# AdaLN block with attention and eight experts: lead, norms, turned sums and the order of layers in a visit rearranged

## Chip, core and metric

One core of a Trainium2 chip runs the whole program. The metric is device time in microseconds. Engines are named TensorE (PE), VectorE (DVE), ScalarE (ACT), GpSimd (POOL) and SyncE (SP), which here only issues transfers.

## What is computed

Two sequences of 1024 tokens and 128 features go through a block with modulation: layer norm, 16-head attention (head size 8), a gated residual, a second layer norm, and eight experts of three layers, of which the two with the largest router probability count for a token. The program runs all eight on every token and weighs them. Cut to what matters:

```python
x = L0_attn_qkv                                       # (2, 1024, 128)
mod = (_silu(L0_c) @ L0_wmod).reshape(2, 6, 1, -1)    # sa, ca, ga, sb, cb, gb
h = _layernorm(x) * (1 + ca) + sa
x = x + ga * attention(h, w_in, b_in, w_out, b_out)   # softmax(q k / sqrt 8) v, 16 heads
h = _layernorm(x) * (1 + cb) + sb
probs = softmax(h @ gate_w.T + gate_b); cw = the two largest of probs, 0 elsewhere
for e in range(8):
    t = relu(h @ w1[e] + b1[e]); t = relu(t @ w2[e] + b2[e])
    out = out + cw[..., e:e+1] * (t @ w3[e] + b3[e])
x = x + gb * out
```

## The kernel before

The program is written engine by engine; semaphores order the engines among each other, and each engine does its own list in the order in which it is written. Nothing is scheduled by a planner. The 2048 tokens stand in four groups of 512 (groups 0 and 1 are the first sequence, "early", 2 and 3 the second, "late").

**Lead** (to about 47 us). The first norm, the modulation, q, k and v, and the first 18 pairs of score rows (`row_scores`), of which VectorE takes the maximum over tiles of 128 x 1024 (`max_tile`, L875). Projections of the late groups, their norms (`normal_rows`, ScalarE L685), the products of b2 with w3 (`bias_products`, L1247) and others stand among the score rows. `keep_busy` (L1119) multiplies the identity with itself. `b1T` and `b2T` are read with one element per descriptor.

**Attention** (to about 357 us). Per step TensorE makes a pair of score rows for the maximum, scores by key (`key_scores`, L1219), and attends with the exponentials (`attend`, L1233); `attend_places` says after which cluster an attend stands. In the last turns (from `TAIL` on) the first sequence's normalisation, output projection, second norm (`ln_norm`, VectorE L868), router (`gate`) and the first layer of visit 0 stand among the key scores.

**Visits**. A visit v is one expert on one sequence (16 in all), in two halves j of 512 tokens. In a half of visit s TensorE's order is: `first_layer(s+1, j)` (three matmuls, L1314), `second_layer(s, j)` (L1326), `last_layer(s-2, j)` (L1340, from visit 8 on L1345). ScalarE's `hidden1` gives h1 twice (L765, L766); VectorE's `split_h1` subtracts the rounded half (L937), which the second layer needs; `weigh` (L947 or L953) multiplies h2 by the router's weight; from visit 8 on `upper_half` (ScalarE) and `lower_half` (VectorE) split h2 for the last layer. Below ASIDE, ScalarE takes h2 out of PSUM (`hidden2`), from ASIDE on VectorE's `weigh` does. Among the visits stand the late groups' output projection (`residual`), norm, transposes (`xn_transposes`), router (`route_logits`, `route_first`, `route_second`), and at the end `sums_out` (ScalarE, L797), `turn_back` (TensorE, L1363) and `add_back` (VectorE, L1051).

Weights of the router reach VectorE as rows by way of DRAM: `gate_columns` (ScalarE L785) takes them from PSUM, SP writes them out and reads them back broadcast. `gate_stack` (ScalarE L792) copies the same PSUM rows for the product with b3.

## Time and profile before

| | |
|---|---|
| runs | 455.41, 456.32, 459.35 us (median 456.32) |
| profiled execution | 455.94 us, its span 454.2 us |
| busy PE, PEld, DVE, ACT, POOL | 428.2, 177.0, 401.5, 357.1, 142.6 us |
| instructions | 9977 |
| mean granted TensorE clock | 0.981 |

The page shows busy times and slices of the span; the answers of the trace are asked for by stretch, by engine in order of time, and by line. A busy TensorE isn't at its peak, since matmuls overlap and their ends are modelled; idle time in brackets names what ended it. A TensorE row of "x14" for seven multiplies counts two passes each.

### The profile page before, as it was taken

To read this page: it belongs to the slowest core of one execution; us is meant where nothing else is said; L and a number is where in the kernel's file an instruction comes from. 1 tells how busy PE (TensorE), PEld (TensorE's weight loads), DVE (VectorE), ACT (ScalarE), POOL (GpSimd) and SP (SyncE) were. 2 spreads that over 40 slices of the span, in tenths; PEclk is the share of its full clock that TensorE was granted. 3 is DMA by queue.
4 is the path that set the end of the run, shared out by engine and by line. 5 is a ranking of instruction groups with operands and counts; after the bars stand their busy time and mean duration, and the time that the engine had idled before them with its cause. 6 is when DMAs were issued, how large, how long until landed. Compare 5 with 4: busy or idle time off the path is not lost. (4 is left out here: it accounts for less than half of the span.)

```text
span 454.2 us, 9977 instructions
## 1 busy us (share of the span) xinstructions
PE 428.2 (94%) x3686; PEld 177.0 (39%) x3686; DVE 401.5 (88%) x536; ACT 357.1 (79%) x556; POOL 142.6 (31%) x311
## 2 busy tenths in 40 slices
PE   8798999999999999999999999999999996999795
PEld 8444322222222222222222222222254564766583
DVE  5768999999999999999999999999965699687695
ACT  1754788989989899898998989999877774466773
POOL 5933686222343112221121211212125336700000
PEclk9959999999999999999999999999999998999999
DMA  7233002112021131221212112020000053305321
GB/s 204 30 45 55 3 12 34 24 23 37 13 36 23 26 38 26 36 35 25 35 27 37 23 24 36 15 37 6 6 7 6 7 176 124 107 12 210 108 93 46
DMA packets 22794, 21.21 MB, mean 47 GB/s; under 512 B 8332, under 2 KB 17610, under 8 KB 22746
## 3 DMA queue, kind: packets, MB, share of 16 engines
q1 hardware_dynamic: 19658, 19.43, 20.8%
q0 software_dynamic: 2528, 0.43, 0.7%
q10 hardware_dynamic: 560, 0.72, 0.5%
q8 instruction: 29, 0.48, 0.4%
q14 instruction: 19, 0.16, 0.1%
HBM read 11.77 MB, written 1.11 MB: 28 GB/s over the span
## 5 line engine op out<-in xcount | busy, mean ns | idle before, releaser
L875 DVE TENSOR_REDUCE tile_max<-ps 128x2 f32<-128x1024 f32 x256 | 296.3, 1216 | 11.2 <-PE ps L1201 11.1
L728 ACT ACTIVATE probs<-ps 128x1024 f32<-128x1024 f32 x341 | 264.9, 808 | 33.9 <-PE ps L1219 28.1
L1233 PE MATMUL ps<-probs,VS 128*9 128x256 f32 x2048 | 142.5, 381 | 0.0
L1219 PE MATMUL ps<-QS,KS 51*128 51x512 bf16 x512 | 134.8, 381 | 2.4 <-ACT probs L728 1.5
L1201 PE MATMUL ps<-KS,QS 48*128 48x512 bf16 x512 | 119.8, 390 | 7.7 <-DVE tile_max L875 2.2
L1233 PEld LDWEIGHTS ps<-probs,VS 128*9 128x9 f32 x2048 | 39.3, 89 | 77.1 <-issue 50.2
L468 POOL DMA_DIRECT2D QS<-max_rows x64 | 35.7, 560 | 84.1 <-ACT max_rows L703 84.1
L1219 PEld LDWEIGHTS ps<-QS,KS 51*128 51x128 bf16 x512 | 33.8, 93 | 67.9 <-issue 34.5
L1201 PEld LDWEIGHTS ps<-KS,QS 48*128 48x128 bf16 x512 | 25.5, 93 | 75.7 <-DVE tile_max L875 45.8
L458 POOL TENSOR_TENSOR max_parts<-neg_max,zeros 128x8 bf16<-128x8 f32 x32 | 6.3, 197 | 124.9 <-DVE neg_max L882 121.5
L765 ACT ACTIVATE h1T<-ps,b1T 128x512 f32<-128x512 f32 x32 | 21.9, 684 | 18.5 <-PE ps L1314 18.5
L937 DVE TENSOR_TENSOR h_parts<-h1T,h_parts 128x512 fp32r<-128x512 f32 x32 | 23.5, 736 | 5.3 <-ACT h_parts L766 5.3
L766 ACT ACTIVATE h_parts<-ps,b1T 128x512 fp32r<-128x512 f32 x32 | 21.7, 678 | 0.0
L1314 PE MATMUL ps<-x_parts,w_later 128*128 128x512 f32 x60 | 20.8, 455 | 0.0
L1326 PE MATMUL ps<-h_parts,w_later 128*128 128x512 f32 x60 | 17.8, 407 | 0.8 <-DVE h_parts L937 0.8
L953 DVE SCALAR_TENSOR_TENSOR h2T<-ps,b_neg,q_parts 128x512 f32<-128x512 f32 x12 | 9.0, 746 | 9.6 <-issue 4.4
L1345 PE MATMUL ps<-h_parts,w_parts 128*128 128x512 f32 x48 | 13.4, 397 | 0.4 <-DVE h_parts L959 0.4
L1314 PEld LDWEIGHTS ps<-x_parts,w_later 128*128 128x128 f32 x60 | 11.2, 192 | 5.5 <-issue 3.9
L1326 PEld LDWEIGHTS ps<-h_parts,w_later 128*128 128x128 f32 x60 | 11.5, 194 | 4.1 <-DVE h_parts L937 1.6
L1314 PE MATMUL ps<-x_parts,w_first 128*128 128x512 f32 x36 | 12.9, 466 | 0.0
L715 ACT COPY o_sb<-ps 128x256 f32<-128x256 f32 x32 | 11.6, 361 | 0.7 <-PE ps L1233 0.7
L1119 PE MATMUL ps<-ident 128*128 128x128 f32 x64 | 10.6, 339 | 1.6 <-POOL ident L426 1.6
(172 smaller groups left out, 393.3 us busy)
## 6 DMA issues: line engine op xcount, KB each, us to landing
q_parts<-cw_rows_dram SPq DMA_DIRECT2D x16, 512.0 KB, 3.7
attnT<-o_sb SPq DMA_DIRECT2D x126, 8.0 KB
KS<-k_parts SPq DMA_DIRECT2D x30, 48.0 KB
QS<-q_parts SPq DMA_DIRECT2D x30, 48.0 KB
x_sb<-in_L_attn_qkv_dram SPq DMA_DIRECT2D x4, 256.0 KB, 5.2
QS<-max_rows POOLq DMA_DIRECT2D x64, 3.0 KB, 2.0
w<-in_L_ffn_w_dram SPq DMA_DIRECT2D x16, 64.0 KB, 2.0
sums<-o_sb SPq DMA_DIRECT2D x63, 2.0 KB
```

The source lines that it names most:

```text
L468: nc.gpsimd.dma_start(QS[row:row + PARTS, slot, half * HALF:(half + 1) * HALF], max_rows[a * PARTS * CH:(a + 1) * PARTS * CH, u % 4, :]).t ...
L728: nc.scalar.activation(probs[:, first % NH:first % NH + wide, :], ps[:, bank:bank + wide, :], ACT.Exp, scale=SCALE).then_inc(probs_rdy, wide)
L765: nc.scalar.activation(h1T[:, at], ps[:, j, :], ACT.Relu, bias=b1T[:, e:e + 1])
L766: nc.scalar.activation(h1_parts[:, 0, at], ps[:, j, :], ACT.Relu, bias=b1T[:, e:e + 1]).then_inc(h1_rdy, 1)
L875: nc.vector.tensor_reduce(tile_max[:, (i // KT) % 4, i % KT, :], ps[:, bank:bank + 2, :], AX.X, ALU.max).then_inc(tile_done, 1)
L937: nc.vector.tensor_tensor(h1_parts[:, 1, at], h1T[:, at], h1_parts[:, 0, at].bitcast(f32), ALU.subtract).then_inc(h1_split, 1)
L1201: ins = mm(ps[:, SMAX0 + 2 * (i % 2) + a, :], QS[r:r + R0, slot, at:at + P], KS[r:r + R0, slot, keys * HALF:(keys + 1) * HALF], start=True ...
L1219: mm(ps[:, ST0 + h % 3, :], KS[r:r + ROWS, slot, kt * P:(kt + 1) * P], QS[r:r + ROWS, slot, half * HALF:(half + 1) * HALF], start=True, st ...
L1233: ins = mm(ps[c * 32:c * 32 + D + 1, AV, 0:QW], VS[:, 2 * n + a, kt, 0:D + 1], probs[:, (2 * i + a) % NH, q * QW:(q + 1) * QW], start=(kt ...
L1314: ins = mm(ps[:, j, :], w12_parts(e, wp, 0), x_parts[:, sp, cols(g)], start=(n == 0), stop=(n == 2))
L1326: ins = mm(ps[:, 2 + j, :], w12_parts(v % NX, wp, 1), h1_parts[:, sp, tokens(v, j)], start=(n == 0), stop=(n == 2))
L1345: ins = mm(ps[:, 4 + g, :], w3_parts[:, e, wp, :], part(v, j), start=False, stop=(e == NX - 1 and n == 2))
```

## The change

**Lead.** `keep_busy` ahead of the score rows makes 12 multiplies, not 7, and a new one makes 3 (in bank AV) after the first two key scores. b1 and b2 are read as 16 contiguous rows, turned by one transpose at score row 12 and copied by ScalarE; POOL's `bias_columns` waits for that. `bias_products` move from score rows 15 and 16 to 16 and 17. The four loads of b3 are issued after the stacks and the first weights. The first attend stands at place 5.

**End of attention.** `xn_transposes` and `gate` of groups 0 and 1 are cut in two halves with key scores or attends between. ScalarE's `hidden1` of visit 0 stands in the last turns, ahead of the last attention output.

**Visits.** In each half the second layer comes first, then the next visit's first layer. ASIDE is 2. The late groups' second norm is ScalarE's `normal_rows`, with shifts from POOL (`shift_of`), no longer VectorE's; their transposes stand after (2, 1) and (4, 0), their gate products after (4, 1). `route_logits` of the second sequence moves from the end of visit 4 to the middle of visit 5. `gate_columns` copies 32 rows, and `gate_stack` is POOL's, from SBUF. `turn_back` and `add_back` of groups 0 and 1 stand one and two visits later.

```diff
-        ASIDE = 3
+        ASIDE = 2
-            places, waiting, since = {}, [], 0
+            places, waiting, since = {5: [0]}, [], 0
...
-            sp.dma_start(b2T[:, :, None], b2.rearrange("n (d u) -> d n u", u=1), allow_slow_non_contiguous=True).then_inc(b12_in, 16)
-            sp.dma_start(b1T[:, :, None], b1.rearrange("n (d u) -> d n u", u=1), allow_slow_non_contiguous=True).then_inc(b12_in, 16)
+            sp.dma_start(b12_rows[0:NX, :], b1).then_inc(b12_in, 16)
+            sp.dma_start(b12_rows[NX:2 * NX, :], b2).then_inc(b12_in, 16)
...
             def bias_columns():
-                pool.wait_ge(b12_in, 32)
+                pool.wait_ge(b12_rdy, 1)
...
+            def gate_stack(b):
+                pool.wait_ge(cwT_rdy, GB * (b + 1))
+                if b > 0:
+                    pool.wait_ge(h3_mm, 2)
+                for j in range(GB):
+                    ins = nc.gpsimd.tensor_scalar(cw_parts[:, j, :], cwT[:, cols(b * GB + j)], 0.0, None, ALU.add)
+                ins.then_inc(cw_split, 1)
+            def shift_of(g):
+                at = slice((g - GB) * GT, (g - GB + 1) * GT)
+                link(nc.gpsimd.tensor_scalar(mean_rstd[:, at], mv[:, tiles(g), 0], -1.0, None, ALU.mult))
+                pool.wait_ge(ln_rstd, G + g + 1)
+                nc.gpsimd.tensor_tensor(mean_rstd[:, at], mean_rstd[:, at], rstd[:, tiles(g)], ALU.mult).then_inc(shift_rdy, 1)
+            gate_stack(0)
             split_weights(3)
             rstd_of(GB, G)
+            shift_of(GB)
             split_weights(4)
             rstd_of(GB + 1, G)
+            shift_of(GB + 1)
...
+            gate_stack(1)
...
                 ended(j, (0,))
+                if j == TAIL + 5:
+                    act.wait_ge(b12_rdy, 1)
+                    hidden1(0, 0)
...
                 ended(j, (3, 4))
+                if j == TAIL + 5:
+                    hidden1(0, 1)
...
-            hidden1(0, 0)
             gate_columns(0)
-            hidden1(0, 1)
-            gate_stack(0)
             for s in range(VISITS):
                 if s + 1 < VISITS:
                     hidden1(s + 1, 0)
+                if s == 3:
+                    normal_rows(GB + 1, x2, G)
                 other_layer(s, 0)
+                if s == 4:
+                    modulate(GB + 1, G, free_bank(GB + 1), 3, 4)
...
                 other_layer(s, 1)
+                if s == 1:
+                    normal_rows(GB, x2, G)
...
-            keep_busy(7)
+            keep_busy(12)
...
+                if i == 12:
+                    pe.wait_ge(q_hi, G)
+                    pe.wait_ge(b12_in, 32)
+                    tr(B12, b12_rows[:, :], ident[0:2 * NX, 0:2 * NX]).then_inc(b12_mm, 1)
-                if i in (15, 16):
-                    bias_products((i - 15) * NX // 2)
+                if i in (16, 17):
+                    bias_products((i - 16) * NX // 2)
...
                 for j in range(2):
+                    if s < VISITS:
+                        second_layer(s, j)
                     if s + 1 < VISITS:
                         first_layer(s + 1, j)
-                    if s < VISITS:
-                        second_layer(s, j)
                     if s >= BEHIND:
                         last_layer(s - BEHIND, j)
...
-                    if (s, j) == (NX + BEHIND + 1, 1):
-                        turn_back(0)
-                        turn_back(1)
+                    if (s, j) in ((NX + BEHIND + 2, 1), (NX + BEHIND + 3, 1)):
+                        turn_back(s - NX - BEHIND - 2)
```

The end of the lead on TensorE, before: `KS,QS` are score rows, `b_diag` the products of b2, `QS,KS` key scores.

```order
L1201 MATMUL ps<-KS,QS 128x512 x2
L1247 MATMUL ps<-w_sb,b_diag 32x128 x4
L1201 MATMUL ps<-KS,QS 128x512 x2
L1247 MATMUL ps<-w_sb,b_diag 32x128 x4
L1201 MATMUL ps<-KS,QS 128x512 x2
L1219 MATMUL ps<-QS,KS 128x512 x3
L1201 MATMUL ps<-KS,QS 128x512 x2
```

And the same place after the change:

```order
L1219 MATMUL ps<-KS,QS 128x512 x4
L1264 MATMUL ps<-w_sb,b_diag 32x128 x4
L1219 MATMUL ps<-KS,QS 128x512 x2
L1264 MATMUL ps<-w_sb,b_diag 32x128 x4
L1237 MATMUL ps<-QS,KS 128x512 x2
L1136 MATMUL ps<-ident 128x128 x3
L1237 MATMUL ps<-QS,KS 128x512
L1219 MATMUL ps<-KS,QS 128x512 x2
```

Both products stand one row pair later, the second right ahead of the key scores, and three multiplies of the identity stand behind the first two key scores.

TensorE in visits 2 to 4 before, from one transpose of normalised rows (`ident,xn`) to the next: `x_parts` is a first layer, `h_parts` a second, `h2T` or `k_parts` with `w_sb` a last.

```order
L1138 MATMUL ps<-ident,xn 128x128 x4
L1314 MATMUL ps<-x_parts,w_later 128x512 x3
L1326 MATMUL ps<-h_parts,w_first 128x512 x3
L1337 MATMUL ps<-cw_parts,b_stack 128x512
L1340 MATMUL ps<-h2T,w_sb 128x512
L1314 MATMUL ps<-x_parts,w_later 128x512 x3
L1326 MATMUL ps<-h_parts,w_later 128x512 x3
L1340 MATMUL ps<-h2T,w_sb 128x512
L1138 MATMUL ps<-ident,xn 128x128 x4
```

The same after the change:

```order
L1155 MATMUL ps<-ident,xn 128x128 x4
L1348 MATMUL ps<-h_parts,w_later 128x512 x3
L1336 MATMUL ps<-x_parts,w_later 128x512 x3
L1362 MATMUL ps<-h2T,w_sb 128x512
L1348 MATMUL ps<-h_parts,w_later 128x512 x3
L1336 MATMUL ps<-x_parts,w_later 128x512 x3
L1362 MATMUL ps<-h2T,w_sb 128x512
L1348 MATMUL ps<-h_parts,w_later 128x512 x3
L1336 MATMUL ps<-x_parts,w_later 128x512 x3
L1362 MATMUL ps<-k_parts,w_sb 128x512
L1155 MATMUL ps<-ident,xn 128x128 x4
```

The second layer leads each half, and there are three halves between the two transposes instead of two.

VectorE in visits 4 and 5 before: `h2T<-ps` is a weighing, `h_parts` a split, `logits` and `r` the router.

```order
L953 SCALAR_TENSOR_TENSOR h2T<-ps,b_neg,q_parts 128x512
L937 TENSOR_TENSOR h_parts<-h1T,h_parts 128x512
L1017 TENSOR_TENSOR logits<-ps,gate_b_bc 128x64
L1018 TENSOR_REDUCE r<-logits 128x8
L1019 TENSOR_TENSOR r_a<-logits,r 128x64
L953 SCALAR_TENSOR_TENSOR h2T<-ps,b_neg,q_parts 128x512
L937 TENSOR_TENSOR h_parts<-h1T,h_parts 128x512
L953 SCALAR_TENSOR_TENSOR h2T<-ps,b_neg,q_parts 128x512
L937 TENSOR_TENSOR h_parts<-h1T,h_parts 128x512
L1031 TENSOR_REDUCE r<-pr 128x8
```

The same after the change:

```order
L975 SCALAR_TENSOR_TENSOR h2T<-ps,b_neg,q_parts 128x512
L959 TENSOR_TENSOR h_parts<-h1T,h_parts 128x512
L975 SCALAR_TENSOR_TENSOR h2T<-ps,b_neg,q_parts 128x512
L959 TENSOR_TENSOR h_parts<-h1T,h_parts 128x512
L1039 TENSOR_TENSOR logits<-ps,gate_b_bc 128x64
L1040 TENSOR_REDUCE r<-logits 128x8
L1041 TENSOR_TENSOR r_a<-logits,r 128x64
L975 SCALAR_TENSOR_TENSOR h2T<-ps,b_neg,q_parts 128x512
L959 TENSOR_TENSOR h_parts<-h1T,h_parts 128x512
L1053 TENSOR_REDUCE r<-pr 128x8
```

The three operations on the logits stand one weighing and one split later, so that one pair is left between them and the rest of the router, not two.

## Rows read from the trace of the kernel before

**Rows 1.** The page's slices of the span: TensorE's granted clock in tenths.

```profile
PEclk9959999999999999999999999999999998999999
```

**Rows 2.** Stretches: length; busy us (instructions) per engine; granted clock; DMA share; GB/s.

```profile
21.00:21.25 0.25, 0.25 (x4) 0.00 (x0) 0.02 (x1) 0.25 (x2) 0.25 (x2) 0.69 0.34 95
34.75:35.00 0.25, 0.25 (x2) 0.00 (x0) 0.22 (x2) 0.00 (x0) 0.00 (x0) 1.00 0.45 49
60.00:340.00 280.00, 273.29 (x2856) 80.75 (x2853) 271.96 (x271) 252.12 (x371) 77.35 (x212) 1.00 0.19 26
382.00:387.00 5.00, 5.00 (x16) 3.35 (x17) 5.00 (x6) 1.93 (x3) 2.83 (x4) 0.66 0.29 110
```

**Rows 3.** Timeline of the lead, TensorE: start us, us, engine line operation [idle before].

```profile
16.90 1.73 PE L1119 MATMUL ps<-ident 128*128 128x128 f32 x14
20.80 0.79 PE L1201 MATMUL ps<-KS,QS 48*128 48x512 bf16 x4 [2.17 <-DMA KS<-k_parts]
...
35.20 0.39 PE L1201 MATMUL ps<-KS,QS 48*128 48x512 bf16 x2
...
36.58 0.39 PE L1201 MATMUL ps<-KS,QS 48*128 48x512 bf16 x2
...
45.72 1.06 PE L1247 MATMUL ps<-w_sb,b_diag 128*32 128x128 f32 x8
...
47.17 0.59 PE L1219 MATMUL ps<-QS,KS 51*128 51x512 bf16 x3
```

**Rows 4.** Timeline of the lead, VectorE.

```profile
21.23 3.49 DVE L875 TENSOR_REDUCE tile_max<-ps 128x2 f32<-128x1024 f32 x3 [1.00 <-PE ps L1201]
...
46.23 5.74 DVE L875 TENSOR_REDUCE tile_max<-ps 128x2 f32<-128x1024 f32 x5
```

**Rows 5.** Timeline of the visits, VectorE.

```profile
342.03 1.08 DVE L868 TENSOR_SCALAR xn<-x_sb,mv,rstd 128x128 f32<-128x128 f32 x4
...
359.99 1.04 DVE L937 TENSOR_TENSOR h_parts<-h1T,h_parts 128x512 fp32r<-128x512 f32 x1
...
378.14 3.71 DVE L868 TENSOR_SCALAR xn<-x_sb,mv,rstd 128x128 f32<-128x128 f32 x4 [1.00 <-issue]
...
399.69 0.75 DVE L953 SCALAR_TENSOR_TENSOR k_parts<-ps,b_neg,q_parts 128x512 f32<-128x512 f32 x1
...
403.67 0.75 DVE L953 SCALAR_TENSOR_TENSOR k_parts<-ps,b_neg,q_parts 128x512 f32<-128x512 f32 x1
...
446.18 0.75 DVE L953 SCALAR_TENSOR_TENSOR k_parts<-ps,b_neg,q_parts 128x512 f32<-128x512 f32 x1
```

**Rows 6.** Timeline of the visits, TensorE.

```profile
381.90 0.66 PE L1138 MATMUL ps<-ident,xn 128*128 128x128 f32 x4 [3.45 <-DVE xn L868]
...
393.26 0.85 PE L1326 MATMUL ps<-h_parts,w_later 128*128 128x512 f32 x3
...
405.39 0.84 PE L1326 MATMUL ps<-h_parts,w_later 128*128 128x512 f32 x3
...
428.27 1.32 PE L1363 MATMUL ps<-ident,hT 128*128 128x128 f32 x8 [2.44 <-ACT hT L797]
429.35 0.95 PE L1314 MATMUL ps<-x_parts,w_later 128*128 128x512 f32 x3
```

**Rows 7.** Timeline of ScalarE: one of the lead, two of the visits.

```profile
23.35 1.63 ACT L685 ACTIVATE xn<-x_sb,mean_rstd,rstd 128x128 f32<-128x128 f32 x4
...
427.44 1.44 ACT L797 ACTIVATE hT<-ps,zeros,gb_cols 128x512 f32<-128x512 f32 x2
430.33 0.69 ACT L765 ACTIVATE h1T<-ps,b1T 128x512 f32<-128x512 f32 x1 [1.45 <-PE ps L1314]
```

**Rows 8.** Groups by line: shapes, count | busy us, mean ns | idle before, releasers.

```profile
L937 DVE TENSOR_TENSOR h_parts<-h1T,h_parts 128x512 fp32r<-128x512 f32 x32 | 23.5, 736 | 5.3 <-ACT h_parts L766 5.3
...
L485 POOL TENSOR_SCALAR g_sgn<-g_sgn 128x256 f32<-128x256 f32 x1 | 0.9, 875 | 0.1
```

**Rows 9.** The chain that ended last, in order of time: start us, us, what.

```profile
431.67 0.68 PE ps L1314 x3
```

More of the change, by code:

```diff
@@ L379, in _ @@
                 raw_weights(v)
+            for k in range(4):
+                sp.dma_start(b3_rows[k * NX:(k + 1) * NX, :], b3).then_inc(b3_in, 16)
             for u in range(ROUNDS):
@@ L705, in _ @@
             rows_of_max(0)
-            for g in range(1, G):
-                v_by_heads(g)
+            v_by_heads(1)
+            v_by_heads(2)
+            act.wait_ge(b12_mm, 1)
+            nc.scalar.copy(b12T[:, :], B12).then_inc(b12_rdy, 1)
+            v_by_heads(3)
             act.wait_ge(b3_mm, 1)
@@ L1131, in _, with xn_transposes @@
             keep_busy(5)
-            def xn_transposes(g, done, bank):
+            def xn_transposes(g, done, bank, some=range(GT)):
                 pe.wait_ge(xn_rdy, done + g + 1)
@@ L1136, in xn_transposes @@
                     pe.wait_ge(hT_rdy, done + g - 1)
-                for t in range(GT):
+                for t in some:
                     ins = tr(ps[:, bank, t * P:(t + 1) * P], xn[:, g % 2, t, :], ident[:, :])
-                ins.then_inc(xnT_mm, 1)
+                if t == GT - 1:
+                    ins.then_inc(xnT_mm, 1)
             def project_qk(g, *which):
@@ L1296, in project_out, with gate @@
                 ins.then_inc(y_mm, 1)
-            def gate(g):
+            def gate(g, some=range(GT)):
                 pe.wait_ge(hT_rdy, G + g + 1)
-                for t in range(g * GT, (g + 1) * GT):
+                for t in (g * GT + n for n in some):
                     at = t % KT * NX
```

97 lines of the change are left out of this document (47 added, 50 removed).

## The prediction

> **What bounds the kernel now.** I read four views in this order. First the page's 40 slices: TensorE's clock stands at 5 tenths in the third slice, at 8 in the thirty-fourth, and at 9 or more in all others [rows 1]. By the order of the program there is a lead that ends at about 47 us, an attention phase to about 357 us, and 16 expert visits after it. Second the table by stretch: from 60 to 340 us VectorE is busy 272.0 of 280 us and TensorE 273.3 [rows 2]. Nothing in the change takes work out of that phase, so it only moves as a block: what the lead gains at its end, the end of the program gains. Third the timelines of the lead, fourth those of the visits. The profiled execution took 455.94 us (span 454.2), 0.4 below the median of 456.32; the sums are made against 455.94.
>
> In the **lead** TensorE's dummy multiplies end at 16.90 + 1.73 = 18.63, and the first score matmul waits for a transfer until 20.80, 2.17 us later [rows 3]. A third of a microsecond after work resumes the granted clock goes from 1.00 to 0.50 (2.4 to 1.2 GHz), and it is back only at 34.75 [rows 2]. VectorE reduces one score tile per 1.16 us when it isn't waiting (three in 3.49), starts at 21.23 and reaches tile 16 at 46.23 [rows 4].
>
> In the **visits** (F, S, L are the first, second and last layer's matmuls of a visit's half; W is VectorE's weighing, P its split of h1) two stops stand out. VectorE's four normalisations at 378.14 take 3.71 us where the same four took 1.08 at 342.03 [rows 5]; TensorE waits 3.45 us for them, and the five microseconds from 382 run at a mean clock of 0.66 [rows 2, 6]. At 428.27 TensorE waits 2.44 us for ScalarE's scaled sums, queued at 427.44 behind that visit's work [rows 6, 7].
>
> **The change, part by part.**
>
> *Lead, gain.* Five more dummy multiplies cost TensorE 5 x 0.25 us (1.73 for seven) and shorten the gap to 0.93 us; they end at 19.87, still ahead of the transfer, so they delay nothing. If the clock holds, the ceiling is VectorE: from 21.23, 16 tiles of 1.16, one join and one bias add (0.4 us together) put tile 16 at 40.2 instead of 46.23, 6.0 us. It won't get all of it: at full clock a row pair with its q or k projection takes 36.58 - 35.20 = 1.38 us [rows 3], 0.22 more than a tile, four times. I take 6.0 - 0.9 = **-5.1** (bounds 0 and -6.0).
>
> *Lead, given back.* The products of b2 move one row pair later. Two halves of 1.06 us stand between the last score rows [rows 3]; now the second half is the last thing ahead of ScalarE's copy, and the first key scores wait for that copy. I get them at about 47.95 instead of 47.17, then three dummy multiplies (0.74) ahead of the next row pair: VectorE misses 1.1 us. **+1.1** (bounds 0 and 2). The bias columns, now rows plus one 16-column transpose and a copy, come just in time: POOL has b2's diagonal some 0.5 us before its first use. SP waits for ScalarE's first projection anyway, so its shorter queue gains nothing, and the b3 rows, moved behind the stacks, fall into its wait for the first attention output: 0.
>
> *End of attention.* Transposes and gate products are cut in halves among key scores, the work is the same and TensorE is nearly without gaps there: 0 (bounds -0.5 and +0.5). Logits come 0.7 us later, but ScalarE's turn for their exponential is later still. hidden1 of visit 0 runs before the last output copy instead of behind it; the copy and so the gate transposes come 0.2 us later on TensorE, the two first splits are ready earlier, and from there I walked both orders: at the end of visit 2's halves TensorE stands at the same place within 0.1 us. What ScalarE saves (stacking, two hidden2 of visit 2) is not on the path: 0.
>
> *Visits 2 to 4.* Normalisation goes to ScalarE, where four take 1.63 us [rows 7]. Its inputs are POOL's: rstd was there when VectorE began at 378.14, and POOL adds two small operations, at most 0.88 each by the nearest row [rows 8], so ScalarE starts by 379.9 and is through by 381.5 at the latest. TensorE's transposes now stand two half visits later (2.25 us each: 393.26 to 405.39 are five and the gate transposes, 0.9): it wants them at 378.45 + 4.5 = 382.9. The wait of 3.45 us is gone, and with it the fall of the clock: 5.0 us at 0.66 lose 1.7. **-5.15** (bounds -4 and -5.5).
>
> *Visits 5 to 8.* Here I expect a loss. With S ahead of F, W starts about 0.95 after S, but P waits for F (0.7 later), the 0.98 from F to ScalarE (429.35 to 430.33) and two activations of 0.69 (1.27 with their overlap) [rows 6, 7], so it can't start before 2.96: VectorE, through with W at 1.65, stands 1.3 us in each half until it lags enough. And the second entry's logits move from visit 4's end into visit 5's middle, ahead of W; the exponential on ScalarE then holds the second hidden1 too. Visit 6 carries 2.7 us of routing on VectorE (from one W at 399.69 to the next at 403.67 are 4.0 us, 1.3 of them W and P), visit 5 eight of those small operations, 2.0 us [rows 5]. Before, the second S of visit 7 came at 405.39, 0.4 us after its split (403.67 and two operations): no wait [rows 6]. Walked from S of visit 5 at zero: its two splits end at 3.6 and 6.45, routing to 8.5, the next W and P to 9.75, so S of visit 7, due at 8.96, waits 0.9; then routing to 12.45, the gate transposes wait 0.4, the next S 0.45. With 0.3 for transfers that follow the routing: **+2.0** (bounds 0 and 3).
>
> *Turning back.* The transposes go one and two visits later, so TensorE no longer waits 2.44 us, nor the 0.4 behind it: **-2.8**. But the two scaled sums (1.44 us) still stand in ScalarE's queue [rows 7], hold that visit's hidden1, and VectorE is now close to the bound (six operations of 0.6 to 0.7 us a visit at their pitch, against six matmul groups of 0.68 on TensorE [rows 9]). My walk has its last W of 446.18 [rows 5] no earlier than before, measured from S of visit 5 [rows 6]: it comes out at 53.7, against 52.9 with F of visit 6 counted ahead of S (0.7). So **+0.9** of idle on VectorE on top.
>
> *Sum:* -5.1 + 1.1 - 5.15 + 2.0 - 2.8 + 0.9 = -9.05. 455.94 - 9.1 = **446.8 us**.
>
> *A row and a rule.* One split beside POOL's weight split took 1.04 us at 359.99, the mean of all 32 is 0.74 [rows 5, 8]: 0.3 for one meeting. POOL's new stacking puts two operations there, 512 elements each; 256 took 0.88 [rows 8], so some 1.75 each. The Trainium skill, "SBUF — State Buffer", section "Who interferes with whom" and the section on its two sides, says that VectorE and GpSimd share one port pair under an exclusive lock that is kept for a whole instruction, for operations with two SBUF inputs too. The stretched normalisations agree with it; by the one row the stacking costs 0.6, by the rule up to 3.5, which is the fourth rival below.
>
> **Rivals.**
> 1. *The clock falls anyway.* For it: the clock stayed low from 21.1 to 34.75 although the timeline shows TensorE hardly idle there, so this stretch doesn't bring it back. Against: TensorE idled 2.44 us before 428.27 without such a fall [rows 6]. Price: the 5.1 stays lost, 451.9.
> 2. *The late losses don't come.* VectorE lags once and then never holds TensorE: the 2.0 and most of 0.9 vanish: 444, and 442 if the lead gives its ceiling too.
> 3. *Slower.* S ahead of F takes 1.4 us of cover from each split. Between F and its S there remain 3.4 us, and F to split takes 2.97: 0.43 of slack. If P queues behind another W or lower half (0.6 to 0.75) each time, S waits in each of some 30 halves. From 0.3 us a half the gain of 9.1 is gone, from 0.46 it ends over 1% slower; at 0.5 it is 446.8 + 15 = 461.8.
> 4. *POOL holds VectorE.* Both stacking operations stand in front of splits that TensorE waits for: +3.5, 450.3.
>
> **How the numbers follow.** Forecast 0.50, rival 1 0.12, rival 2 0.20, rival 3 0.05, rival 4 0.13. The range reaches from rival 2 with the lead's ceiling to rival 1: 441 to 452. A measurement here tells about 1% (4.6 us) from no change. The forecast, rivals 2 and 4 end over 1% faster: 0.83, less 0.01 for the edge, 0.82; rival 1 falls on the edge, within 1%: 0.13; slower 0.05.
>
> **What would show it.** The lead: granted clock 1.00 from 20 to 40 us and tile 16 near 42.2. The bias products: first key scores 1 us after the last row pair, and VectorE idle there. Visits 2 to 4: no wait before the second normalised transposes, clock 1.00. Visits 5 to 7: TensorE waiting for P before S of visit 7 and for the routing before the gate transposes. The end: no wait at the turned sums, but VectorE waiting for hidden1 after them. I'm wrong in direction if TensorE waits for P before most S.

## The result and the profile after

| | before | changed |
|---|---|---|
| median of 20 executions | 456.65 us (454.69 to 459.35) | 453.33 us (449.13 to 457.21) |
| ratio | | 0.990, 95% interval 0.987 to 0.993 |
| busy DVE, ACT, POOL | 401.5, 357.1, 142.6 us | 398.1, 358.3, 149.9 us |

The change makes the kernel faster by 0.7 to 1.3%. Ratios here and below are taken over the executions within 1.5% of the fastest of their kernel, which leaves out the three slowest of the changed kernel's twenty (by the two medians the ratio is 0.993), and one execution of experiment e8 (566.28 us, mean clock 0.655) stands in no figure. The forecast was 446.8 us, with a range of 441 to 452, and the median lies above the range. The profiled execution of the changed kernel is the slowest of its twenty (457.21 us), so its sum is read stretch by stretch, not as a whole.

What sorts the twenty executions is the mean granted clock that stands beside each of them:

| mean granted clock | executions | time, us |
|---|---|---|
| 1.000 | 4 | 449.13 to 449.63 (mean 449.4) |
| 0.992 | 2 | 451.53, 451.70 |
| 0.988, 0.989 | 8 | 453.02 to 453.79 |
| 0.985 | 1 | 454.95 |
| 0.978 to 0.981 | 5 | 455.65 to 457.21 |

So the miss of 6.5 us has two parts: 2.6 us are missing even where the clock never falls, and another 3.9 where it falls as it most often does. In 17 executions of the kernel before that ran beside the first experiments the mean clock went from 0.970 to 0.985: it never held all the way there.

The page of the profile after, with the clock's slices to be laid beside [rows 1]:

```profile
span 455.5 us, 10018 instructions
...
PEclk9959999999999999999999999999998699999999
```

The old dip in the third slice is still there, the one in the thirty-fourth has gone, and a new one stands in the thirty-first and thirty-second. By stretch, with the columns of [rows 2]:

```profile
20.00:35.00 15.00, 13.03 (x41) 5.23 (x41) 9.69 (x9) 7.56 (x18) 7.79 (x12) 0.66 0.36 48
35.00:45.00 10.00, 8.45 (x49) 4.94 (x50) 9.14 (x10) 4.89 (x18) 3.89 (x10) 1.00 0.37 58
350.00:360.00 10.00, 10.00 (x51) 3.69 (x43) 5.76 (x23) 3.53 (x7) 0.68 (x1) 0.53 0.02 3
380.00:390.00 10.00, 10.00 (x41) 6.88 (x40) 8.42 (x17) 7.33 (x14) 8.35 (x11) 1.00 0.52 167
```

A clock of 1.00 is 2.4 GHz, 0.50 is 1.2. From 20 to 35 us it is at 0.66 in the mean (before, the same stretch had 0.54), from 350 to 360 at 0.53, and where the kernel before had lost it, around 382 us, it holds.

TensorE and VectorE in the lead, to be laid beside [rows 3, 4]:

```profile
16.46 2.84 PE L1136 MATMUL ps<-ident 128*128 128x128 f32 x24
21.45 0.61 PE L1219 MATMUL ps<-KS,QS 48*128 48x512 bf16 x4 [2.14 <-DMA KS<-k_parts]
```

```profile
15.04 0.69 DVE L918 TENSOR_TENSOR q_parts<-h2T,q_parts 128x512 bf16<-128x512 f32 x1
...
21.88 4.85 DVE L897 TENSOR_REDUCE tile_max<-ps 128x2 f32<-128x1024 f32 x4 [2.09 <-PE ps L1219]
...
45.64 2.35 DVE L897 TENSOR_REDUCE tile_max<-ps 128x2 f32<-128x1024 f32 x2
49.26 4.69 DVE L897 TENSOR_REDUCE tile_max<-ps 128x2 f32<-128x1024 f32 x4 [1.27 <-PE ps L1219]
```

The dummy multiplies took longer as planned (2.84 us), but the gap behind them is 2.14 us, no shorter than the 2.17 of before: TensorE came to them 0.44 us earlier, and the key rows landed 0.65 later. Tile 16 comes at 45.64, 0.6 ahead of before, and tile 18 waits 1.27 us.

TensorE in the visits, to be laid beside [rows 6], and VectorE's splits beside [rows 8]:

```profile
364.89 0.97 PE L1348 MATMUL ps<-h_parts,w_first 128*128 128x512 f32 x3
...
387.23 0.60 PE L1155 MATMUL ps<-ident,xn 128*128 128x128 f32 x4
...
391.85 0.94 PE L1348 MATMUL ps<-h_parts,w_later 128*128 128x512 f32 x3
...
399.76 0.98 PE L1348 MATMUL ps<-h_parts,w_later 128*128 128x512 f32 x3 [0.61 <-DVE h_parts L959]
...
403.06 0.98 PE L1348 MATMUL ps<-h_parts,w_later 128*128 128x512 f32 x3 [0.77 <-DVE h_parts L959]
...
405.79 1.05 PE L1376 MATMUL ps<-ident,cw 128*32 128x128 f32 x8 [0.20 <-DVE cw L1069]
...
414.32 0.96 PE L1348 MATMUL ps<-h_parts,w_first 128*128 128x512 f32 x3 [0.25 <-DVE h_parts L959]
...
432.58 0.60 PE L1385 MATMUL ps<-ident,hT 128*128 128x128 f32 x4
433.67 0.98 PE L1348 MATMUL ps<-h_parts,w_later 128*128 128x512 f32 x3 [0.49 <-DVE h_parts L959]
```

```profile
L959 DVE TENSOR_TENSOR h_parts<-h1T,h_parts 128x512 fp32r<-128x512 f32 x32 | 26.1, 818 | 13.7 <-ACT h_parts L767 13.7
```

The second layer of visit 9 in the kernel before:

```profile
412.27 0.96 PE L1326 MATMUL ps<-h_parts,w_first 128*128 128x512 f32 x3
```

The second transposes of normalised rows (387.23) and the turned sums (432.58) wait for nothing any more. From the second layer of visit 0 (364.89) to that of visit 5 (391.85) are 27.0 us, where it was 32.2 (361.08 to 393.26): 5.2 less, as forecast. But the second layers of visits 6 and 7 wait 0.61 and 0.77 us for a split, and from the second layer of visit 5 (391.85) to that of visit 9 (414.32) are 22.5 us, where it was 19.0 before (393.26 to 412.27) and 21.0 was forecast. The splits take 818 ns in the mean, not 736, and VectorE stands 13.7 us ahead of them, not 5.3.

### The profile page after: what moved, and what is told of

The parts are those of the page before. It is cut to its first block, busy times and chain, and to the rows that moved or that the text cites. A ratio compares the mean times of both kernels' runs of the same rounds, so it can differ in the third digit from the quotient of the medians.

```text
span 455.5 us, 10018 instructions
## 1 busy us (share of the span) xinstructions
PE 431.5 (95%) x3703; PEld 178.4 (39%) x3703; DVE 398.1 (87%) x528; ACT 358.3 (79%) x559; POOL 149.9 (33%) x319
## 4 chain that ended last, share of the span: by engine, by line
DVE 56%; PE 27%; POOL 5%; ACT 4%; issue 4%; DMA 3%; ACTq 0%; POOLq 0%; DVEq 0%
DVE tile_max L897 48%; PE ps L1251 6%; PE ps L1237 4%; PE ps L1219 3%; PE ps L1336 3%; PE ps L1348 3%; DVE h_parts L959 2%; PE ps L1362 2%; PE ps L1167 1%; PE ps L1176 1%; DVE h_parts L981 1%; ACT h_parts L767 1%; ACT h1T L766 1%; DVE neg_max L904 1%; POOL xg L547 1%
## 5 line engine op out<-in xcount | busy, mean ns | idle before, releaser
L1251 PE MATMUL ps<-probs,VS 128*9 128x256 f32 x2048 | 144.0, 384 | 0.0
L1237 PE MATMUL ps<-QS,KS 51*128 51x512 bf16 x512 | 136.3, 385 | 2.2 <-ACT probs L754 0.9
L959 DVE TENSOR_TENSOR h_parts<-h1T,h_parts 128x512 fp32r<-128x512 f32 x32 | 26.1, 818 | 13.7 <-ACT h_parts L767 13.7
L766 ACT ACTIVATE h1T<-ps,b12T 128x512 f32<-128x512 f32 x32 | 22.0, 687 | 15.4 <-PE ps L1336 15.4
L1348 PE MATMUL ps<-h_parts,w_later 128*128 128x512 f32 x60 | 19.5, 434 | 2.8 <-DVE h_parts L959 2.6
L767 ACT ACTIVATE h_parts<-ps,b12T 128x512 fp32r<-128x512 f32 x32 | 21.9, 684 | 0.0
L1336 PE MATMUL ps<-x_parts,w_later 128*128 128x512 f32 x60 | 17.0, 392 | 0.0
L1367 PE MATMUL ps<-h_parts,w_parts 128*128 128x512 f32 x48 | 13.4, 398 | 1.0 <-DVE h_parts L981 1.0
L1348 PE MATMUL ps<-h_parts,w_first 128*128 128x512 f32 x36 | 12.4, 452 | 0.7 <-DVE h_parts L959 0.7
L975 DVE SCALAR_TENSOR_TENSOR k_parts<-ps,b_neg,q_parts 128x512 f32<-128x512 f32 x16 | 11.9, 744 | 0.1
L1136 PEld LDWEIGHTS ps<-ident 128*128 128x128 f32 x80 | 11.3, 227 | 1.8 <-POOL ident L429 1.6
```

The lines of the kernel that those rows point to most:

```text
L766: nc.scalar.activation(h1T[:, at], ps[:, j, :], ACT.Relu, bias=b1T[:, e:e + 1])
L767: nc.scalar.activation(h1_parts[:, 0, at], ps[:, j, :], ACT.Relu, bias=b1T[:, e:e + 1]).then_inc(h1_rdy, 1)
L959: nc.vector.tensor_tensor(h1_parts[:, 1, at], h1T[:, at], h1_parts[:, 0, at].bitcast(f32), ALU.subtract).then_inc(h1_split, 1)
L1136: mm(ps[:, bank, 0:P], ident[:, :], ident[:, :], start=True, stop=True)
L1237: mm(ps[:, ST0 + h % 3, :], KS[r:r + ROWS, slot, kt * P:(kt + 1) * P], QS[r:r + ROWS, slot, half * HALF:(half + 1) * HALF], start=True, st ...
L1251: ins = mm(ps[c * 32:c * 32 + D + 1, AV, 0:QW], VS[:, 2 * n + a, kt, 0:D + 1], probs[:, (2 * i + a) % NH, q * QW:(q + 1) * QW], start=(kt ...
```

## The experiments

Each kernel is timed beside the kernel before; ratios are to it. There were four such groups (e1 to e4, e5 to e8, e9 to e12, e13 to e15), with medians of the kernel before from 456.4 to 457.5 us, so a difference of under 1 us between two groups needs the traces too. "Held" gives the executions with a mean granted clock of 0.999 or more, and their number. Each kernel has one profile.

| | median us (count) | ratio, interval | held |
|---|---|---|---|
| changed kernel | 453.33 (20) | 0.990, 0.987 to 0.993 | 449.1 to 449.6 (4) |
| e1 cover | 452.11 (6) | 0.989, 0.985 to 0.992 | 449.8, 450.2 (2) |
| e2 twelve | 456.07 (12) | 0.996, 0.993 to 0.999 | none |
| e3 memset | 452.80 (6) | 0.988, 0.984 to 0.992 | 449.3, 449.3 (2) |
| e4 cover, F first | 448.73 (6) | 0.984, 0.980 to 0.987 | 447.1, 448.3 (2) |
| e5 logits | 448.68 (5) | 0.982, 0.979 to 0.985 | none |
| e6 no busy | 447.70 (6) | 0.981, 0.978 to 0.984 | 446.8 to 447.0 (3) |
| e7 turn | 450.82 (6) | 0.987, 0.983 to 0.991 | 448.6, 449.0 (2) |
| e8 norm | 453.16 (5) | 0.991, 0.988 to 0.995 | none |
| e9 best | 446.46 (6) | 0.978, 0.975 to 0.982 | 446.1 to 446.9 (5) |
| e10 fill | 448.03 (6) | 0.982, 0.978 to 0.986 | 447.3 to 448.7 (4) |
| e11 whole | 446.08 (6) | 0.977, 0.974 to 0.980 | 445.8 to 446.1 (4) |
| e12 stack | 451.60 (6) | 0.989, 0.985 to 0.993 | 449.6 to 450.5 (3) |
| e13 early | 452.16 (12) | 0.991, 0.988 to 0.994 | 449.0 to 449.1 (3) |
| e14 best, early | 446.61 (6) | 0.979, 0.975 to 0.983 | 444.2, 444.5 (2) |
| e15 F first | 451.43 (6) | 0.986, 0.982 to 0.991 | 446.3 (1) |

### The lead: e1, e2, e3, e13

**e1**: the gap filled with multiplies.

```diff
-            keep_busy(12)
+            keep_busy(21)
```

> The changed kernel with 21 dummy multiplies ahead of the score rows instead of 12. Theory A (the lead's gain failed only because the last key transfer landed 0.65 us later and the gap stayed at 2.14 us): nine multiplies of 0.24 us close the gap, the clock stays at 1.00 from 20 to 40 us, tile 16 starts near 41, and the time is about 449.4 us, 3.9 under the changed kernel's median of 453.3. Rival B (the clock falls in the lead for another reason than this gap): a fall at 21 to 34 us as before and about 453. What is then missing to the predicted 446.8 (2 to 3 us) is not the lead's.

In its profile the clock stands at 1.00 from the first slice to the last. VectorE in the lead:

```profile
41.69 2.34 DVE L897 TENSOR_REDUCE tile_max<-ps 128x2 f32<-128x1024 f32 x2
45.31 4.70 DVE L897 TENSOR_REDUCE tile_max<-ps 128x2 f32<-128x1024 f32 x4 [1.27 <-PE ps L1219]
```

Tile 16 comes at 41.69, 4.5 us ahead of the kernel before, and the first output projection at 332.78 instead of 336.33: the lead is worth 3.55 us where the clock holds. In the changed kernel's profile, with the fall in the lead, the same projection starts at 336.69, 3.9 us later than in e1:

```profile
336.69 1.16 PE L1315 MATMUL ps<-w_out_g,attnT 128*128 128x128 f32 x8
```

```profile
332.78 1.16 PE L1315 MATMUL ps<-w_out_g,attnT 128*128 128x128 f32 x8
```

Yet the median moved by 1.2 us only: four of six executions still have a mean clock of 0.988 to 0.992. Theory A is right on this gap and wrong in taking it for the whole; the held executions (449.8, 450.2) are no faster than those of the changed kernel (449.4).

**e2**: the kernel before with 12 multiplies instead of 7, nothing else. 

> The kernel before with only the first dummy multiplies at 12 instead of 7. If the prediction's step holds by itself (transfer lands where it did, at 20.80, the gap becomes 0.93 us), the clock holds and the time is 456.6 - 4 to 5 = 452 us. If POOL's issue of the stacks is late here too, or the clock falls with a gap of 0.9 us, the time stays at 456.6.

The key rows landed at 21.37 here, the gap was 1.78 us, and in the profile the clock held from 20 to 35 us; then it fell elsewhere: 0.83 from 35 to 45, 0.89 from 45 to 60, 0.74 from 350 to 360, 0.83 from 380 to 390. Median 456.07, a gain of 0.1 to 0.7%. By the median the lead's part alone, without the rest of the change, brings next to nothing. Four of the twelve executions, at mean clocks of 0.989 to 0.992, took 452.0 to 452.8 us, the time expected for a lead at full clock; that the clock fell elsewhere in the others is seen in one profile only.

**e3**: the changed kernel with a memset on GpSimd behind its transfers.

```diff
-            nc.gpsimd.memset(VS[:, :, :, D:D + 1], 1.0).then_inc(stacks_set, 1)
             first_pair(pool, 1)
+            nc.gpsimd.memset(VS[:, :, :, D:D + 1], 1.0).then_inc(stacks_set, 1)
```

> The changed kernel with POOL's memset of the ones in VS (0.57 us) behind its part of the first stacks instead of ahead. Theory A2 (the landing of the last key rows is set by POOL's queue, which was held by a small operation that took 0.79 us instead of 0.27 beside VectorE): POOL's first issue starts 0.45 earlier, the first scores at about 21.0 instead of 21.45, gap 1.7 us; tile 0 0.45 us earlier. The time moves by 0 to -0.5 us if the clock falls all the same, and towards 449 if a gap of 1.7 us is short enough. Rival: SP's part lands last, and the first scores stay at 21.4.

GpSimd issued its first transfer at 16.42 all the same, and the scores started at 21.36. The memset had overlapped with the issue; it was not what held it. What does is seen in the changed kernel on GpSimd, beside VectorE's operation at 15.04 above:

```profile
15.05 0.79 POOL L447 TENSOR_SCALAR mean_rstd<-mv 128x8 f32<-128x8 f32 x1
...
16.50 0.76 POOL L295 DMA_DIRECT2D QS<-q_parts  x1
```

An operation on 128 x 8 numbers took 0.79 us; the same took 0.27 and 0.26 in the profiles of e2 and e15, where the small operation behind it took 0.69 and 0.56 instead. It ends at 15.84, 0.11 behind VectorE's subtraction of two arrays (15.04 + 0.69). The Trainium skill, "SBUF — State Buffer", section "SBUF: two separate sides", says that a GpSimd operation that reads SBUF and a VectorE operation with two inputs from SBUF exclude each other for a whole instruction; by that rule a small GpSimd operation that comes a hundredth of a microsecond too late pays for the whole of VectorE's, and the trace agrees here. In the kernel before, GpSimd's two operations were through just as VectorE's began, and its first transfer was issued at 15.83. The late landing isn't the change's doing: e2, whose GpSimd program is that of the kernel before, issued its first transfer at 16.42.

**e13**: both small operations and the memset behind the first six of GpSimd's transfers, all else as changed.

```diff
+            first_start(pool, 1)
             link(nc.gpsimd.tensor_scalar(mean_rstd[:, :], mv[:, GB * GT:, 0], -1.0, None, ALU.mult))
...
-            first_pair(pool, 1)
+            first_rest(pool, 1)
```

> The changed kernel with GpSimd's two shift operations and its memset of VS behind the first six of its stack transfers instead of ahead of them. Theory (those operations, one of which took 0.79 us beside VectorE, hold up the last key rows): GpSimd's first transfer is issued near 15.2 instead of 16.5, the first scores start at 20.2 to 20.6, when SP's part has landed, and the gap behind the 12 multiplies is 0.9 to 1.3 us, as predicted; the clock then holds from 20 to 35 us, and the median falls from 453.3 to 449 to 451. Rival (the landing is set elsewhere, by the sources or the transfers themselves): first scores at 21.4, time unchanged. Rival (the clock falls with a gap of 1 us too): first scores early, clock 0.66 from 20 to 35 us, time 0.5 to 1 us lower.

GpSimd, TensorE and VectorE in its profile:

```profile
14.78 0.78 POOL L295 DMA_DIRECT2D QS<-q_parts  x1
```

```profile
16.86 2.84 PE L1145 MATMUL ps<-ident 128*128 128x128 f32 x24
20.73 0.61 PE L1228 MATMUL ps<-KS,QS 48*128 48x512 bf16 x4 [1.03 <-DMA KS<-k_parts]
```

```profile
21.16 9.14 DVE L906 TENSOR_REDUCE tile_max<-ps 128x2 f32<-128x1024 f32 x8 [0.97 <-PE ps L1228]
...
41.01 2.35 DVE L906 TENSOR_REDUCE tile_max<-ps 128x2 f32<-128x1024 f32 x2
```

This is the lead as forecast: issue at 14.78, a gap of 1.03 us (0.93 forecast), the clock at 1.00 throughout, and tile 16 at 41.01, where 46.23 - 5.1 = 41.1 was the forecast. The median is 452.16 all the same, with a ratio that can't be told from the changed kernel's: 3 of 12 executions hold the clock, the others stand at 0.980 to 0.992. So the landing explains the gap, but a short gap alone doesn't move the median; where the other nine executions lost the clock, no profile shows.

Where the clock falls, by the profiles: with the gap filled (e1, e4 to e12, e14) it held from 20 to 35 us in all eleven, but in e7 it fell right behind (0.83 from 35 to 45). With 1.76 to 2.17 us left it fell there in four (before, changed, e3, e15) of five and held in e2. In e3 this is the only fall, and its profiled execution, 453.40 us at a mean clock of 0.989, is like the most frequent ones of the changed kernel: their 3.9 us over the held executions are what a fall in the lead alone costs. Which fall each of them had, no profile shows. The most frequent other place is the end of attention; here are the stretches of e5, whose gap was filled:

```profile
20.00:35.00 15.00, 13.52 (x69) 6.41 (x67) 13.01 (x13) 10.78 (x26) 9.50 (x18) 1.00 0.37 49
345.00:350.00 5.00, 5.00 (x40) 2.21 (x40) 1.37 (x7) 2.79 (x4) 1.63 (x2) 0.73 0.03 7
350.00:355.00 5.00, 5.00 (x20) 1.98 (x19) 4.38 (x17) 1.67 (x3) 0.00 (x0) 0.59 0.00 0
```

It fell right behind the gate products (8 columns each) at 344 to 347 us; the changed kernel, e2, e7, e8, e14 and e15 show the same between 345 and 360 us, and e1, e3, e4, e6, e9 to e13 don't.

### The order of the layers: e4, e15, and what else is in the visits

**e4**: e1, with the first layer ahead of the second again.

```diff
-                    if s < VISITS:
-                        second_layer(s, j)
                     if s + 1 < VISITS:
                         first_layer(s + 1, j)
+                    if s < VISITS:
+                        second_layer(s, j)
```

> The first kernel of this group (21 dummy multiplies) with the first layer ahead of the second again in each half visit, all else as changed. Theory A (the order in the half visit costs some 2 to 3.5 us in visits 5 to 8, since VectorE's splits lose the cover of a first layer): the second layer of visit 9 stands 19 to 20.5 us after that of visit 5, not 22.5, and the time is 1 to 3 us under the first kernel of this group. Rival C (the loss is the router's operations and POOL beside VectorE, whatever the order): no difference within 0.5 us. Rival D (the order gains by itself, by shorter waits of TensorE elsewhere): 1 us or more slower.

Median 3.4 us lower than e1, spans at full clock 445.0 against 447.9. TensorE, and the splits of e1 and of e4:

```profile
383.47 0.85 PE L1348 MATMUL ps<-h_parts,w_later 128*128 128x512 f32 x3
...
393.44 0.96 PE L1348 MATMUL ps<-h_parts,w_later 128*128 128x512 f32 x3 [0.78 <-DVE h_parts L959]
...
396.16 1.05 PE L1376 MATMUL ps<-ident,cw 128*32 128x128 f32 x8 [0.90 <-DVE cw L1069]
...
404.64 0.97 PE L1348 MATMUL ps<-h_parts,w_first 128*128 128x512 f32 x3
```

```profile
L959 DVE TENSOR_TENSOR h_parts<-h1T,h_parts 128x512 fp32r<-128x512 f32 x32 | 26.4, 827 | 13.4 <-ACT h_parts L767 13.4
```

```profile
L959 DVE TENSOR_TENSOR h_parts<-h1T,h_parts 128x512 fp32r<-128x512 f32 x32 | 23.7, 743 | 7.1 <-ACT h_parts L767 7.0
```

From the second layer of visit 5 to that of visit 9 it is now 21.2 us, not 22.4 as in e1. But the order costs all along: from visit 0's second layer to visit 5's 27.0 us in e1 and 26.0 here, and from visit 9's to the last 30.6 and 29.9. The last stretch holds one first layer more in e1 (0.7 us), which in e4 stands ahead of visit 0's second layer, where e4's stretch is 0.4 us longer. So the order is worth 1.0 + 1.2 + 0.4 = 2.6 us; the other 0.3 of the spans' 2.9 is the first scores' start, 21.15 here and 21.42 in e1. VectorE's wait ahead of the splits is halved (13.4 to 7.1), and the splits come out from beside GpSimd's weight splits (827 to 743 ns).

**e15**: the same edit alone in the changed kernel, without the longer cover.

> The changed kernel with only the order of the two layers in each half visit undone. Theory (the order costs 2.9 us whatever the lead's clock does, since all of it arises behind 357 us): median 453.3 - 2.9 = 450.4, and with the clock held throughout 446.5 to 447. Rival (the gain seen with the longer cover came from the clock): under 1 us.

Where the clock held it took 446.30, 3.1 under the changed kernel's 449.4; the median is 1.9 lower. The order's price doesn't hang on the lead's clock: in its profile the clock fell in the lead as in the changed kernel's, and from visit 0's second layer to visit 5's and on to visit 9's it took 26.0 and 21.4 us, where the changed kernel took 27.0 and 22.5. The clock fell twice:

```profile
20.00:25.00 5.00, 3.37 (x18) 1.79 (x19) 3.46 (x4) 3.23 (x8) 4.91 (x8) 0.87 0.29 49
25.00:30.00 5.00, 5.00 (x16) 1.95 (x14) 3.61 (x4) 1.67 (x6) 2.56 (x4) 0.50 0.41 48
350.00:355.00 5.00, 5.00 (x35) 2.08 (x27) 2.60 (x12) 2.36 (x4) 0.51 (x1) 0.66 0.03 6
```

**e12**: e1, with the stacking for b3 on ScalarE again, behind each `gate_columns`, and GpSimd's taken out.

```diff
+            def gate_stack(b):
+                if b > 0:
+                    act.wait_ge(h3_mm, 2)
+                for g in range(b * GB, (b + 1) * GB):
+                    ins = nc.scalar.copy(cw_parts[:, g % GB, :], ps[0:4 * NX, cwT_bank(g), :])
+                ins.then_inc(cw_split, 1)
```

> The changed kernel with 21 dummy multiplies (452.1 us; 449.9 where the clock holds; VectorE's 32 splits take 827 ns in the mean), and the stacking back on ScalarE from PSUM instead of on GpSimd. The prediction's fourth rival (GpSimd's stacking holds VectorE, up to 3.5 us): the splits fall towards 740 ns, and the time falls by 1 to 3.5 us. Theory A (the splits are stretched because the second layer's place brings them beside GpSimd's weight splits; the stacking meets no split that matters): the splits stay above 780 ns and the time moves by less than 0.7 us.

```profile
L967 DVE TENSOR_TENSOR h_parts<-h1T,h_parts 128x512 fp32r<-128x512 f32 x32 | 26.4, 827 | 13.5 <-ACT h_parts L765 13.5
```

The splits take 827 ns, as in e1, and the median differs by 0.5 us, less than either kernel's spread. The two operations do take long on GpSimd (3.01 and 3.50 us a pair in the changed kernel), but VectorE's splits beside them took 0.83 (367.88) and 0.68 us (407.57). Rival 4 is out; the stretched splits come with the order (827 ns in e1, 743 in e4).

**e5**: e4, with `route_logits(1)` at the end of visit 4 again.

```diff
-                if s == 5:
+                if s == 4:
                     route_logits(1)
```

> Taken as the base: the changed kernel with 21 dummy multiplies and the first layer ahead of the second (448.7 us; second layer of visit 5 to that of visit 9: 21.2 us). One part more is undone: the second sequence's logits go back to the end of visit 4. Theory A (the logits beside a weighing and a split of visit 5 push the whole router of VectorE behind, so that TensorE waits 0.78 us for a split in visit 7 and 0.90 for the router's weights): VectorE was idle 2.4 us before the logits' old place, so they cost nothing there; the stretch shrinks to about 20 us and the time falls by 1.0 us (bounds 0.5 and 1.7). Rival C (the stretch is set by the router's length, not by where it starts): below 0.3 us.

The stretch from visit 5 to visit 9 falls to 20.4 us: the wait of 0.78 for the split in visit 7 is gone, the 0.90 for the router's weights stays. At a mean clock of 0.996 e5 took 447.37, 447.93 and 448.68, e4 448.54 and 448.93: 0.7 us in the mean, at the low end of theory A. The two groups' executions overlap; the trace's 21.2 - 20.4 = 0.8 bears it out.

**e7**: e4, with `turn_back` and `add_back` of groups 0 and 1 at their old places.

> The same base with the turned sums of the first two groups back at their old places on TensorE and VectorE. The prediction gave the move 2.8 us, less 0.9 of idle time on VectorE that remains. Theory: TensorE waits about 2.4 us for the scaled sums again, and the time is 1.9 us higher (bounds 1 and 3). Rival: ScalarE's queue in this version stands otherwise and the wait is under 1 us, so that the move is worth less than 0.5.

```profile
423.66 1.78 PE L1386 MATMUL ps<-ident,hT 128*128 128x128 f32 x8 [2.44 <-ACT hT L820]
```

The wait of 2.44 us is back to the hundredth. Held executions are 448.6 and 449.0 against 447.1 and 448.3, 1.1 us in the mean (by their spans, 446.8 and 446.9 against 445.0 and 445.7, 1.5); 1.9 were expected, with bounds of 1 and 3. Behind the wait the clock fell in this profile:

```profile
424.00:426.00 2.00, 2.00 (x9) 1.74 (x8) 0.00 (x0) 0.27 (x1) 0.00 (x0) 0.50 0.41 150
```

In the kernel before it stood at 1.00 behind the same wait.

**e8**: e4, with the second sequence's norm on VectorE, TensorE's transposes at their new places.

```diff
-                if s == 1:
-                    normal_rows(GB, x2, G)
...
+                if s == 1:
+                    ln_norm(x2, GB, G)
                 weighs(s, 1, True)
+                if s == 2:
+                    ln_norm(x2, GB + 1, G)
```

> The same base with the second sequence's second norm back on VectorE, TensorE's transposes staying at their new, later places. Theory A (the wait of 3.45 us went because the rows come earlier from ScalarE, and VectorE's four operations take 2 to 3.7 us beside GpSimd): the time rises by 1.5 to 3 us, since VectorE's splits are pushed behind, and TensorE waits at the second transposes or at the splits of visit 3. Rival E (the later place of the transposes alone removed the wait): TensorE doesn't wait for the rows and the time moves by less than 0.7 us.

VectorE's second four operations take 3.73 us, as in the kernel before:

```profile
378.48 3.73 DVE L884 TENSOR_SCALAR xn<-x_sb,mv,rstd 128x128 f32<-128x128 f32 x4 [0.30 <-issue]
```

TensorE no longer waits for them but for the split behind them:

```profile
383.52 1.15 PE L1346 MATMUL ps<-h_parts,w_later 128*128 128x512 f32 x3 [2.43 <-DVE h_parts L953]
```

and from 383 to 388 us the clock is at 0.66 again, the figure of before. The median is 4.4 us over e4, but no execution held the clock, and in the profile it fell at the end of attention too. The stretch in question tells it alone: from visit 0's second layer to visit 5's are 30.45 us, 26.0 in e4, so the move is worth 4.5. Moving the work to ScalarE removed the stop; a later place of the transposes alone only hands it on to the splits.

### The rest of the lead, the end of attention, and the best version: e6, e9, e10, e11, e14

**e6**: e4 without `keep_busy(3, AV)`.

> The same base without the three dummy multiplies behind the first key scores. The prediction charged 0.74 us for them. If they stand on the path, VectorE's tile 18 comes 0.7 us earlier (idle before it 0.5 instead of 1.27) and the time falls by 0.7; if they keep the clock up at the start of the attention phase, a fall of the clock shows between 43 and 60 us and the time rises by 1 to 4 us.

VectorE's tile 18 waits 0.29 instead of 1.27, but ScalarE's first exponentials then hold TensorE (0.62 us at 45.12), and from tile 0 to the first output projection it is 310.74 us against 310.92: the three multiplies cost 0.2, not 0.74, and no fall of the clock follows where they stood.

**e9**: e4 with both edits of e5 and e6.

> The changed kernel with four things set otherwise: 21 dummy multiplies in the lead, first layer ahead of second, the second sequence's logits at their old place, no dummy multiplies behind the first key scores. If the four measured differences add up (2.9 for the order, 0.7 for the logits, 0.2 for the multiplies, and the lead's clock held), it takes 446.2 us where the clock holds all the way, and the median is about 447.5, 1.3% under the changed kernel's.

As added up: 446.1 and 446.4 at a mean clock of 1.000, median 446.46.

**e10**: e9 with `keep_busy(1, 3)` behind each half of the gate products of groups 0 and 1.

> The kernel ahead of this one with one dummy multiply (0.24 us) behind each of the four halves of the first sequence's gate products, where the clock was seen to fall at 347 to 350 us in several profiles. Theory A (TensorE at the 8-column gate products and the 9-row attends does so little in this stretch that the clock falls): the fall from 346 to 357 us goes, executions agree with each other within 1 us and take 446.2 to 446.8. Rival B (the falls there have another reason): mean clocks of 0.99 and lower remain in most executions, and the median is up by 0 to 0.9 us.

Up by 1.2 us where the clock held, and two of six executions are still at 0.992 and 0.996. Theory A falls as put; what makes the clock fall behind the gate products in one execution and not in the next stays open.

**e11**: e9 with the transposes and gate products of groups 0 and 1 in one piece, as before.

> The first kernel of this group with the transposes and gate products of the first two groups uncut again, as before the change. Theory (cutting costs or gains nothing by itself, as the prediction had it): the same median within 0.7 us. Rival (the cut spreads thin work over a longer stretch and brings the fall of the clock at 347 to 357 us): the falls go and the median is 1 us or more lower. Rival (whole blocks of transposes hold up the key scores): 0.5 us or more longer between 330 and 357 us.

From the first output projection to visit 0's second layer it is 24.4 us, with the cuts 25.0 (332.63 to 357.06, 332.89 to 357.87): cutting costs 0.55 us there, 0.4 by the medians, with the first layer ahead of the second; in the changed kernel's order it wasn't tried. No execution is below 0.995. At 446.08 us this is the fastest median, 2.0 to 2.6% under the kernel before, and faster than the changed kernel.

**e14**: e11 with e13's transfers and 16 multiplies.

> The best version so far (446.1 us: clock held by multiplies, first layer first, logits and cuts as before) with the same earlier transfers and 16 multiplies instead of 21. If VectorE's row of tiles starts 1.0 us earlier (20.8 instead of 21.85) and stays back to back, the end comes 0.8 to 1.0 us earlier: 445.2. If the late groups' normalised rows, now 0.4 us later from ScalarE, take their place as the bound of the lead, it stays at 446.

Where the clock held it took 444.23 and 444.49, 1.5 us under e11; 0.85 of it is tile 0, which starts at 21.05 instead of 21.90. Four of six executions lost the clock (0.985 to 0.996), one of them to 450.43, so by the median it can't be told from e11.

## Why the prediction was wrong, step by step

- **Lead, gain (-5.1).** The step that failed. It took the landing of the key rows as fixed (20.80), the multiplies to end at 19.87, and the gap of 0.93 that is left as short enough for the clock to hold. In the changed kernel the rows landed 0.65 later, through a small GpSimd operation beside VectorE, the multiplies ended 0.57 earlier (16.46 + 2.84 = 19.30), the gap was 2.14, the clock stood at 0.66 from 20 to 35 us, and tile 16 came 0.6 us ahead of before, not 5.1 (the sign that was named, tile 16 near 42.2, took in the 1.1 given back, which arises behind that tile). With the gap at 1.03 (e13) or filled (e1) the profiles show the step's own size (tile 16 at 41.01 and 41.69), but the medians moved by 1.2 us only, since most executions still lose the clock somewhere. Rival 1, which I gave 0.12, is what most executions show: the clock falls anyway, in the lead or at the end of attention. Its price by the time at the most frequent mean clock is 3.9 us. What I held against it, a wait of 2.44 us without a fall, was one execution: behind the same wait the clock fell in e7. Why it falls in one execution and not in the next stays open.
- **Lead, given back (+1.1).** VectorE's idle time is there (1.27 us, rows of the lead above). Of the three multiplies' share (0.74) only 0.2 is real, since ScalarE holds TensorE there without them.
- **End of attention (0).** Two misses: the cuts cost 0.4 to 0.55 (e9 against e11), at the edge of the bound, and a fall of the clock at 350 us wasn't thought of. I had also found both orders of the first visits to end "at the same place within 0.1 us"; e1 against e4 shows 1.0 us for visits 0 to 4.
- **Visits 2 to 4 (-5.15).** The mechanism was right: with the norm back on VectorE, its 3.7 us, TensorE's stop and the clock at 0.66 are back (e8). The size agrees in the sum only. Moving the norm is worth 4.5 us, the order takes 1.0 away (e4), and 1.7 come from parts of the change that no run separates (32.2 in the kernel before, 30.45 in e8).
- **Visits 5 to 8 (+2.0).** The places were right (waits ahead of visit 7's second layers and of the gate transposes), the size was not: 22.5 - 19.0 = 3.5 us, and rival 2 (no loss here) is out. Of these the order is 1.2 (e4), the logits 0.8 (e5); 1.4 stay over the kernel before, a wait of 0.90 for the router's weights among them. The walk charged a weighing and a split with 1.3 us together throughout; in the trace splits beside GpSimd's weight splits took up to 1.76 us (387.34 in e1), and the order costs in every stretch, 2.6 in all.
- **Turning back (-2.8, +0.9).** The mechanism was right: the wait of 2.44 us is gone, and a wait for a split behind it is there (0.49 at 433.67). It is worth 1.1 to 1.5 us by e7, where 1.9 was forecast; the end behind the last second layer, which the walk left out, is 0.55 us longer with the move (10.50 in e4, 9.95 in e7).
- **The rule on the port (rival 4).** The stacking is harmless (e12). The exclusion itself is real in this kernel, at places that I hadn't weighed: in the lead, and between the splits and GpSimd's weight splits.

Where the clock holds, e1 tells the stretches apart, by the starts of TensorE's groups:

| stretch | before | e1 | difference | forecast |
|---|---|---|---|---|
| start to first output projection | 336.33 | 332.78 | -3.55 | -4.0 |
| to visit 0's second layer | 24.75 | 24.63 | -0.1 | 0 |
| to visit 5's | 32.18 | 26.97 | -5.2 | -5.15 |
| to visit 9's | 19.01 | 22.41 | +3.4 | +2.0 |
| to the last, and to the end | 32.01 + 9.92 | 30.64 + 10.47 | -0.8 | -1.9 |

The sum is -6.3 where -9.05 was forecast: 455.94 - 6.3 = 449.6 us, and the changed kernel's held executions took 449.4. So of the 2.6 us that are missing there, visits 5 to 8 are the largest part. The second row holds one first layer fewer than before and the last one more (0.7 us), since the second layer now stands ahead. Rival 3, splits that hold TensorE in every half, named the right mechanism for the order at too high a price: 2.6 us over some 30 halves are 0.1 us a half, where it set the turn at 0.3.

## What to carry to other kernels

Where executions of one kernel differ by 2%, sort them by mean granted clock before comparing anything, and judge an edit at like clock, unless it moves the clock itself, as e8 does; a gain that is "the clock holds" is worth only the share of executions in which it does, and the fall may turn up at another place once one gap is closed. Putting the waiting consumer ahead of independent work on an in-order queue takes away the cover of everything that the consumer waits for; price it in every stretch, also where the walk shows slack. A landing time in one profile may hang on an operation that missed another engine's by hundredths of a microsecond: shift the schedule a little in thought before taking it as fixed.

## What was not expected of the hardware

- A GpSimd operation on 128 x 8 numbers took 0.27 us in the kernel before and 0.79 beside a 0.69 us subtraction on VectorE, and GpSimd's first transfer was issued 0.67 us later (16.50 for 15.83).
- The clock fell at the end of attention with TensorE busy throughout (10.00 of 10 us from 350 to 360 in the changed kernel), behind matmuls of 8 and 9 columns or rows, in some executions only; four more multiplies of 128 columns there didn't settle it (e10).
- Four normalisations on VectorE took 3.71 us in the kernel before and 3.73 in e8: what looked like a chance meeting with GpSimd comes out the same when everything around it has moved. In both, GpSimd begins its splits right behind the last operation that the normalisations wait for (378.02 before, 378.34 in e8).
